# Four-layer recurrent and cross-attention kernel: another interleaving of two tiles, with the large products cut into segments

**Profiler page.** How to read it: one execution, slowest core, us unless ns; L and a number is a source line. 1 busy time by engine, 2 the same in 40 slices (tenths; PEclk the granted TensorE clock), 3 DMA queues, 4 the chain that set the end, 5 groups by cost and what they waited for, 6 DMA issues and landing times.

```text
span 2707.3 us, 44369 instructions
## 1 busy us (share of the span) xinstructions
PE 2334.9 (86%) x15364; PEld 1548.1 (57%) x15364; DVE 1343.0 (50%) x2579; ACT 1193.9 (44%) x2492; POOL 832.1 (31%) x651
## 2 busy tenths in 40 slices
PE   4688988888888898988899888888988899888878
PEld 3356555565566555655565556555655565556645
DVE  2464454546545464454546545464454645545443
ACT  2344434445444444444445444444444444444343
POOL 3242241323313342242323313332142422423222
PEclk8699999999999999999999999999999999999999
DMA  6000000000000000000000000000000000000000
GB/s 171 13 5 5 17 5 17 1 10 12 5 17 5 12 6 5 17 5 15 3 5 17 5 17 1 13 9 5 17 5 13 5 5 17 5 17 1 5 1 5
DMA packets 82574, 34.76 MB, mean 13 GB/s; under 512 B 61892, under 2 KB 81640, under 8 KB 82408
## 3 DMA queue, kind: packets, MB, share of 16 engines
q1 hardware_dynamic: 80676, 30.85, 4.5%
q10 hardware_dynamic: 1732, 1.27, 0.2%
HBM read 27.91 MB, written 4.19 MB: 12 GB/s over the span
## 4 chain that ended last, share of the span: by engine, by line
PE 49%; issue 25%; DVE 17%; ACT 5%; POOL 4%; DVEq 0%; POOLq 0%; ACTq 0%
PE bank L1032 19%; PE bank L1374 5%; DVE mx L1636 4%; PE bank L1295 3%; PE bank L1085 3%; PE bank L1184 3%; PE bank L1257 3%; DVE probs L1640 3%; DVE scan L1575 2%; PE bank L1407 2%; PE bank L1317 2%; DVE scan L1568 2%; PE bank L1054 2%; POOL b_tok L660 1%; DVE sx L1515 1%
## 5 line engine op out<-in xcount | busy, mean ns | idle before, releaser
L700 POOL TENSOR_TENSOR arena<-arena,head 128x512 f32<-128x512 f32 (+1 forms) x224 | 351.1, 1593 | 673.5 <-ACT arena L775 380.7
L898 ACT ACTIVATE probs<-probs 128x512 f32<-128x512 f32 x320 | 201.4, 629 | 371.4 <-DVE probs L1640 371.1
L1636 DVE TENSOR_REDUCE mx<-bank 128x8 f32<-128x512 f32 (+1 forms) x320 | 219.2, 685 | 139.4 <-PE bank L1257 84.5
L1184 PEld LDWEIGHTS bank<-ident,probs 128*128 128x128 f32 x1280 | 146.2, 144 | 234.9 <-issue 114.2
L775 ACT ACTIVATE probsT<-bank 128x512 f32<-128x512 f32 x320 | 188.5, 589 | 182.7 <-PE bank L1184 181.5
L1184 PE MATMUL bank<-ident,probs 128*128 128x128 f32 x1280 | 211.3, 289 | 50.1 <-ACT probs L898 26.1
L1640 DVE TENSOR_TENSOR probs<-bank,mx 128x512 f32<-128x512 f32 x320 | 221.1, 691 | 19.1
L1627 DVE TENSOR_TENSOR b_tok<-bank,b_tok 128x512 f32<-128x512 f32 x64 | 44.2, 691 | 374.8 <-PE bank L1374 279.2
L675 POOL TENSOR_TENSOR scan<-scan,rT 128x512 f32<-128x512 f32 x128 | 188.8, 1494 | 120.5 <-DVE scan L1575 120.5
L1295 PE MATMUL bank<-arena,qT 128*64 128x512 f32 x768 | 207.1, 618 | 0.0
L754 ACT ACT_TABLE_LOAD x131 | 168.1, 1283 | 14.6 <-issue 12.3
(11 more groups left out here) (232 smaller groups left out, 4374.1 us busy)
## 6 DMA issues: line engine op xcount, KB each, us to landing
Kaug<-in_mask_Bx1xSxS_ff SPq DMA_DIRECT2D x64, 128.0 KB, 2.7
x_tok<-in_x SPq DMA_DIRECT2D x16, 256.0 KB, 2.7
ctx_tok<-in_ctx SPq DMA_DIRECT2D x16, 256.0 KB, 2.7
out<-b_tok SPq DMA_DIRECT2D x16, 256.0 KB, 2.2
m_w<-in_L_xattn_mlp_w SPq DMA_DIRECT2D x2, 1024.0 KB
fc_w<-in_L_xattn_fc_w SPq DMA_DIRECT2D x1, 1024.0 KB
proj_w<-in_L_xattn_proj_w SPq DMA_DIRECT2D x1, 1024.0 KB
crow<-in_ctx SPq DMA_DIRECT2D x32, 4.0 KB
```

The source lines that it names most:

```text
L700: pool.tensor_tensor(dst, src[:, None, :].to_broadcast([P, CH, n_keys]), head16[:, :, None].to_broadcast([P, CH, n_keys]), ALU.mult)\
L898: act.activation(slot, slot, ACT.Exp).then_inc(sig[f"exp{layer}"], 1)
L1184: ins = pe.transpose(bank("T", layer, n)[:, m * P:(m + 1) * P], probs[n % 3][:, m * P:(m + 1) * P], ident[:])
L1636: dve.tensor_reduce(top, scores, AX, ALU.max).then_inc(sig["vector_step_x"], own_x.one())
```

**Old kernel.**

| | before |
|---|---|
| median of 3 runs | 2715.45 us (2715.39 to 2717.19) |
| the profiled execution | 2709.05 us, span 2707.3 us, mean granted TensorE clock 0.956 |
| TensorE (PE) busy | 2334.9 us, 86% of the span |
| VectorE (DVE) busy | 1343.0 us, 50% |
| ScalarE (ACT) busy | 1193.9 us, 44% |
| GpSimd (POOL) busy | 832.1 us, 31% |
| the chain of waits that ended last | PE 49%, issue 25%, DVE 17%, ACT 5%, POOL 4% |

**Task.**

```python
def _L0(x, state, ...):
    xn = _ln(x, ln1_w, ln1_b)
    sx = _token_shift(xn, state[:, i1])
    xxx = jnp.tanh((xn + sx * maa_x) @ maa_w1).reshape(b, l, 5, 1, EXTRA_MAA)
    xxx = jnp.matmul(xxx, maa_w2).reshape(b, l, 5, E)
    x5 = xn[:, :, None] + sx[:, :, None] * (maa_stack + xxx)
    w = jnp.exp(-jnp.exp(time_decay + jnp.tanh(x5[:, :, 1] @ decay_w1) @ decay_w2))
    r, k, v = x5[:, :, 3] @ Wr.T, x5[:, :, 0] @ Wk.T, x5[:, :, 2] @ Wv.T   # as (b, l, H=32, S=8)
    g = jax.nn.silu(x5[:, :, 4] @ Wg.T)
    def step(s, rkvw):
        r_t, k_t, v_t, w_t = rkvw
        a = k_t[:, :, :, None] * v_t[:, :, None, :]
        out = jnp.einsum('bhk,bhkd->bhd', r_t, u * a + s)
        return (a + w_t[:, :, :, None] * s, out)
    _, outs = jax.lax.scan(step, s0, xs)
    ...
    att = ((a4 - m) * jax.lax.rsqrt(var + EPS)).reshape(b, l, E) * gn_w + gn_b   # a4: att by head of 8
    x = x + att * g @ Wo.T
    xn2 = _ln(x, ln2_w, ln2_b)
    sx2 = _token_shift(xn2, state[:, i0])
    rr = jax.nn.sigmoid((xn2 + sx2 * ffn_maa_r) @ ffn_Wr.T)
    kk = jnp.square(jax.nn.relu((xn2 + sx2 * ffn_maa_k) @ ffn_Wk.T))
    return x + rr * (kk @ ffn_Wv.T)

def _L2(hidden_states, encoder_hidden_states, mask, ...):
    ...                                     # attention of 16 heads of 16, cproj, residual
    y = layer_norm(hidden, ln2_w, ln2_b)
    y = jax.nn.gelu(y @ fc_w + fc_b, approximate=True)
    return residual + (y @ proj_w + proj_b)

def _L3(x, latents, attention_mask, ...):
    h = jnp.concatenate([x, latents], axis=1)
    ...                                     # attention of 16 heads over the 128 rows of h, out_w, residual
    out = rmsnorm(attn_out, postnorm_w)
    return jax.nn.gelu(out @ mlp_w1 + mlp_b1) @ mlp_w2 + mlp_b2 + residual

x = _L0(x, ctx, ...)
x = _L1(x, ctx, mask, ...)
x = _L2(x, ctx, mask, ...)
x = _L3(ctx, x, mask, ...)
```

**Patch.** The products fc, proj, m1 and m2 become four segments each. The v and r products (`y_proj 2`) and the g product (`y_proj 3`) move into attention 2. The four scan rounds (`y_rep`, `y_p`, `y_col`) and the bonus product move from in and before attention 2 to behind it, between the parts of fc and proj and on to the start of attention 3. The group norm and the Wo product (`y_mean`, `y_var`, `y_gate`, `y_wo`) move into attention 3, the steps behind them later in it, and the kv product behind the first part of m1. Every product and every elementwise operation is the same as before.

```diff
 ORDER = [
     "x_turn2", "y_norm", "x_qkv1", "y_turn", *steps_of(1, 0, 1), "y_shift", *steps_of(1, 2, 3), "y_maa",
     *steps_of(1, 4, 4), "y_x5 0", *steps_of(1, 5, 5), "y_x5 1", *steps_of(1, 6, 6), "y_x5 2", *steps_of(1, 7, 7),
     "y_proj 0", "y_x5 3", *steps_of(1, 8, 9), "y_x5 4", *steps_of(1, 10, 11), "x_half1", *steps_of(1, 12, 12),
-    "y_proj 1", *steps_of(1, 13, 13), "x_out1", "y_proj 2", "x_kv2", "x_turn3", "y_rep 0", "x_q2", "y_proj 3",
-    *steps_of(2, 0, 1), "y_rep 1", "y_p 0", *steps_of(2, 2, 3), "y_col 0", "y_rep 2", "y_p 1", *steps_of(2, 4, 4),
-    "y_col 1", "y_rep 3", *steps_of(2, 5, 6), "y_p 2", *steps_of(2, 7, 7), "y_bonus", *steps_of(2, 8, 8), "x_half2",
-    "x_out2", "y_p 3", "y_col 2", "y_col 3", "x_turn4", "y_mean", "x_fc", "y_var", "x_proj", "y_gate", "x_kc3",
-    "x_turn5", "y_wo", "x_qkv3", *steps_of(3, 0, 2), "y_turn2", *steps_of(3, 3, 4), "y_mix_k", *steps_of(3, 5, 6),
-    "y_mix_r", *steps_of(3, 7, 11), "x_half3", *steps_of(3, 12, 13), "x_out3", "y_rk", "x_turn6", "y_kv", "x_m1",
-    "x_m2",
+    "y_proj 1", *steps_of(1, 13, 13), "x_out1", "x_kv2", "x_turn3", "x_q2",
+    *steps_of(2, 0, 1), "y_proj 2", *steps_of(2, 2, 3), "y_proj 3", *steps_of(2, 4, 8), "x_half2",
+    "x_out2", "y_rep 0", "y_bonus", "x_turn4", "x_fc 0", "y_p 0", "x_fc 1", "y_rep 1", "x_fc 2", "y_col 0",
+    "x_fc 3", "y_p 1", "x_proj 0", "y_rep 2", "x_proj 1", "y_col 1", "x_proj 2", "y_p 2", "x_proj 3", "y_rep 3",
+    "x_kc3", "y_col 2", "x_turn5", "x_qkv3", "y_p 3", *steps_of(3, 0, 0), "y_col 3", *steps_of(3, 1, 1), "y_mean",
+    *steps_of(3, 2, 3), "y_var", *steps_of(3, 4, 5), "y_gate", *steps_of(3, 6, 6), "y_wo", *steps_of(3, 7, 9),
+    "y_turn2", *steps_of(3, 10, 11), "y_mix_k", "x_half3", *steps_of(3, 12, 13), "y_mix_r", "x_out3", "y_rk",
+    "x_turn6", "x_m1 0", "y_kv", *parts_of("x_m1", 1, 3), *parts_of("x_m2"),
 ]
...
-            def x_fc(j):
-                pe.wait_ge(*taken(j, "xn4T"))
-                hidden(j, "fc", fc_w)
...
+            def hidden(j, name, w, k):
+                pe.wait_ge(*spare(j, name, k))
+                for e in range(MH):
+                    m = MH * k + e
+                    ins = columns(bank(name, k)[:, e * T:(e + 1) * T], lambda c: w[:, c, m * P:(m + 1) * P],
+                                  lambda c: xT[:, c])
+                ins.then_inc(fills(name, k), 1)
+
+            def x_fc(j, k):
+                if k == 0:
+                    pe.wait_ge(*taken(j, "xn4T"))
+                hidden(j, "fc", fc_w, k)
+
+            def mlp_product(j, name, w, hidden_of, part):
+
+                if part == 0:
+                    pe.wait_ge(*spare(j, name))
+                p, first = part // 2, part % 2 * MI // 2
+                for m in range(first, first + MI // 2):
+                    if p == 0 and m % MH == 0:
+                        pe.wait_ge(*taken(j, hidden_of, m // MH))
+                    ins = pe.matmul(bank(name)[:, p * E:(p + 1) * E], hT[:, m, p * P:(p + 1) * P], w[:, m],
+                                    start=m == 0, stop=m == MI - 1)
+                if part == 3:
+                    ins.then_inc(fills(name), 1)
```

More of the change, by code:

```diff
@@ L75, in steps_of, with parts_of @@
     return [f"x_att{layer} {s}" for s in range(first, last + 1)]
+def parts_of(segment, first=0, last=3):
+    return [f"{segment} {k}" for k in range(first, last + 1)]
 ORDER = [
@@ L141, in psum_plan @@
         "x_half2": [("cproj",)],
-        "x_turn4": [("xn4T",)], "x_fc": [("fc", m) for m in range(MI // MH)], "x_proj": [("proj",)],
+        "x_turn4": [("xn4T",)], **{f"x_fc {m}": [("fc", m)] for m in range(MI // MH)}, "x_proj 0": [("proj",)],
         "x_turn5": [("x5T",)], "x_kc3": [("k3", c) for c in range(C)], "x_qkv3": [("q3",)] + [("v3", p) for p in range(NP)],
-        "x_half3": [("out3",)], "x_turn6": [("xn6T",)], "x_m1": [("m1", m) for m in range(MI // MH)], "x_m2": [("m2",)],
+        "x_half3": [("out3",)], "x_turn6": [("xn6T",)], **{f"x_m1 {m}": [("m1", m)] for m in range(MI // MH)}, "x_m2 0": [("m2",)],
         "y_turn": [("crow",), ("xn1T",)], "y_maa": [("maa",)], **{f"y_x5 {n}": [("x5", m)] for n, (m, _) in enumerate(MIX)},
@@ L160, in psum_plan @@
         else:
-            if kind == "x_m2":
+            if segment == "x_m2 0":
                 turn["x"] += 2
@@ L718, in x_att2 @@
                         key_block(2, n + 2, L)
-            def x_fc(j):
+            def x_fc(j, k):
+                if k > 0:
+                    return
                 pool.wait_ge(sig["z_ready_x"], nth(j, "z_ready_x", 3 * NP))
@@ L960, in x_turn4, with hidden, x_fc @@
                 per_chunk(j, ("xn4T",), lambda c: xT[:, c], lambda c: dict(bias=col(2, "ln2_b", c), scale=col(2, "ln2_w", c)))
-            def hidden(j, name, bias):
+            def hidden(j, name, bias, k):
                 table(GELU_TANH)
[L964 to L973, removed]
+                act.wait_ge(*full(j, name, k))
+                for e in range(MH):
+                    m = MH * k + e
+                    ins = act.activation(hT[:, m], bank(name, k)[:, e * T:(e + 1) * T], ACT.Gelu_apprx_tanh,
+                                         bias=bias[:, m:m + 1])
+                ins.then_inc(drains(name, k), 1)
+            def x_fc(j, k):
+                hidden(j, "fc", fc_b, k)
             def x_turn5(j):
@@ L991, in x_turn6, with x_m1 @@
                 per_chunk(j, ("xn6T",), lambda c: xT[:, c], lambda c: dict(scale=col(3, "postnorm_w", c)))
-            def x_m1(j):
-                hidden(j, "m1", m1_b)
+            def x_m1(j, k):
+                hidden(j, "m1", m1_b, k)
             run(act, {"y_norm": y_norm, "y_wo": y_wo, "x_out1": x_out1, "x_out2": x_out2, "x_out3": x_out3, "y_turn": y_turn, "y_maa": y_maa, "y_proj": y_proj, "y_rep": y_rep, "y_mean": y_mean,
@@ L1367, in mlp_product @@
[L1367 to L1376, removed]
@@ L1378, in x_proj, with x_fc @@
-            def x_proj(j):
-                mlp_product(j, "proj", proj_w, "fc")
+            def hidden(j, name, w, k):
+                pe.wait_ge(*spare(j, name, k))
+                for e in range(MH):
+                    m = MH * k + e
+                    ins = columns(bank(name, k)[:, e * T:(e + 1) * T], lambda c: w[:, c, m * P:(m + 1) * P],
+                                  lambda c: xT[:, c])
+                ins.then_inc(fills(name, k), 1)
+            def x_fc(j, k):
+                if k == 0:
+                    pe.wait_ge(*taken(j, "xn4T"))
+                hidden(j, "fc", fc_w, k)
@@ L1382, in x_turn5, with x_proj @@
+            def x_proj(j, part):
+                mlp_product(j, "proj", proj_w, "fc", part)
             def x_turn5(j):
@@ L1439, in x_turn6, with x_m1, x_m2 @@
                 turn(j, "xn6T", z_tok)
[L1441 to L1446, removed]
+            def x_m1(j, k):
+                if k == 0:
+                    pe.wait_ge(*taken(j, "xn6T"))
+                hidden(j, "m1", m1_w, k)
+            def x_m2(j, part):
+                mlp_product(j, "m2", m2_w, "m1", part)
             run(pe, {"y_turn": y_turn, "y_maa": y_maa, "y_x5": y_x5, "y_proj": y_proj, "y_bonus": y_bonus, "y_rep": y_rep,
@@ L1683, in x_out2, with x_proj @@
                 norm(j, b_tok, z_tok, "x", 3, EPS5)
-            def x_proj(j):
-                add_product(j, "proj", b_tok, 3)
+            def x_proj(j, part):
+                if part == 3:
+                    add_product(j, "proj", b_tok, 3)
             def x_qkv3(j):
@@ L1705, in x_out3, with x_m2 @@
                 norm(j, c_tok, z_tok, "x", 4, EPS6, rms=True)
-            def x_m2(j):
-                add_product(j, "m2", b_tok, 5)
+            def x_m2(j, part):
+                if part == 3:
+                    add_product(j, "m2", b_tok, 5)
             run(dve, {"y_norm": y_norm, "y_shift": y_shift, "y_x5": y_x5, "y_proj": y_proj, "y_bonus": y_bonus,
```

**Forecast.** The prediction took TensorE's idle time in a 162.5 us tile as all the change can alter. Its terms, -5 + 2 + 4.5 - 1 = +0.5 us a tile, times 15, gave about 8 us more: 2723 us, range 2675 to 2770.

**Outcome.** The kernel now needs 8.4% more time.

The changed kernel takes 2938.99 us (median of 4 runs, 2930.21 to 2956.65) against 2715.42 us: a ratio of 1.0836 with a 95% interval of 1.0776 to 1.0896. The prediction was 2723 us. The profiled execution took 2930.21 us with a span of 2928.5 us.

What follows compares the result with a forecast made beforehand.

Steps and rivals of the forecast that it cites:

- likeliest case: Whole kernel: slower, about 8 us more, 2723 us; chance of slower 0.47.
- Attention 2 and the products ahead of it: Around attention 2: scan rounds gone, v, r, g products as filling, two norms uncovered; about 5 us less idle a tile.
- Rounds around fc: Feed-forward stage: rounds mostly fit, but the bonus product waits for its bank; about 2 us more idle a tile.
- Group norm in attention 3: Attention 3: group norm steps cross four engines, with queues behind key blocks; 4 to 5 us more idle a tile.
- kv behind the first m1 product: At m1: kv behind the first m1 segment hides most of its 1.7 us wait, about 1 us less idle.
- The added table load: Attention 3: the group norm's reciprocal root adds a table load, within the 4 to 5 us more idle time.
- The strongest case for the other side: Attention 3: softmax chain has slack, moved products fill its gaps; 2.5 us a tile saved, 2678 us; chance of faster 0.40.

**Why the prediction was wrong.**

The forecast was 2723 us, 8 us slower than before, with a range up to 2770 us. The direction of the likeliest case was right; the size was off by a factor of nearly 30: 2939 us was measured, 223 us slower.

**The main cause.** The change takes products of the recurrent stream (layer 0) away from places where they filled TensorE's waits, and puts most of them where they fill none or make new ones, so that TensorE's waits are longer and more; and on this kernel a wait costs twice, as idle time and by the low clock behind it. Of the 221 us that the span grew, 81 us are idle time and 141 us are the same 15364 matmuls taking longer. Time at half clock rose from 9.7 to 25.9 us a loop step, and 10.1 us of that is in attention 3, which had none. That this is a cause and not a companion is shown by the changed kernel with 30 products a tile that nobody reads put into its waits: with 13 us more work a tile for TensorE it took 2816 us instead of 2939 us (by the ratios 131 us less), and low clock fell to 7.9 us a tile. What remains, a ratio of 1.0355 or 96 us, stands with less low clock than before the change; it is idle time and those unread products, together 124 us more than the idle time before. Part of it is dead work that overran the waits, so that kernel gives an upper bound for what the waits alone cost.

**The step that failed.** The prediction summed idle time alone: -5 around attention 2, +2 around fc, +4.5 in attention 3, -1 at the kv product, +0.5 us a tile in all. It quoted a granted clock of 0.94 in attention 2 from the rows and gave the clock no term, as if the work that moves always took the same time. By the traces the idle time grew by 5.2 us a tile, not 0.5 us, and the clock was the larger term. Term by term:

- *Attention 2 and the products ahead of it, -5 us idle.* Mis-sized: -2.6 us in attention 2 and +2.3 us in the keys, values and queries ahead of it, -0.3 us together. The reading of attention 2 was right: VectorE's scan rounds made the waits, and without them it is busy 8.2 us of 20.5 us. But the v, r and g products were then counted as filling for waits that had gone with the rounds, while they left two norms and two drains (ScalarE's copies out of PSUM) uncovered. With these products put back ahead of attention 2 in the changed kernel, it took 2856 us instead of 2939 us, and attention 2 idled 1.9 us without any filling.
- *Rounds around fc, +2 us idle.* About right: +2.4 us, 1.7 us in the norm ahead of fc and 0.7 us in the fc stage. The wait of the bonus product for its bank is there at 2.9 us, behind the norm. But the norm's stretch also has 4.0 us of low clock a tile, after 1.2 us. The share of the rounds is the difference between two kernels, one with only the group norm and kv part of the change (ratio 1.0443) and one with the whole change but v, r, g ahead of attention 2 (1.0572): 1.3%, some 35 us.
- *Group norm in attention 3, +4.5 us idle.* The mechanism was right and the size rather high, +3.0 us: Wo waits 1.45 us for the gate, the last sum over the state 1.11 us for GpSimd behind its key blocks, block 7's transposes 1.76 us because the norm behind Wo holds VectorE. But idle time was the wrong measure of it, since attention 3 also runs 10.1 us a tile at low clock. The kernel with this part and the kv move alone (the order of before up to layer 3's inputs, the changed order behind) took 2826 us, 4.4% slower, over half of the loss, half of it idle time (56 us) and half longer matmuls (57 us). Attention 3 became 7.7 us a tile longer, and the products moved into it hardly shortened the stages that they left: the fc stage took 26.3 instead of 26.6 us, with its waits uncovered and more low clock (3.8 instead of 1.1 us). With unread products in the waits of that kernel the fc stage took 24.4 us.
- *kv behind the first m1 product, -1 us.* Wrong: the stage's idle time did not fall (2.2 to 2.3 us). The wait of kv for GpSimd (1.72 us) had also covered the drain of m1's input; now the first m1 product waits 1.82 us for that drain, and it runs at half clock for the most part, 3.40 us for eight matmuls, where eight kv matmuls took 1.99 us.
- *The added table load.* There, 146 instead of 131 loads of 1283 ns; no run here separates its part. The Trainium skill ("ScalarE: Activation LUTs", section What ACT_TABLE_LOAD costs) gives the same 1283 ns.

The strongest case for the other side, that the moved products would fill gaps of attention 3 for a gain to 2678 us, did not come: attention 3 idled 8.0 us a tile instead of 5.0 us.

**What stays open.** How the loss divides between clock and chain depends on the form: of the changed kernel's span 141 of 221 us are longer matmuls, of the kernel with the group norm part alone 57 of 113 us. Unread products in the waits gave back over half of the loss in the first and 1.9 of 4.4% in the second, where they overran the waits. Why attention 3 of the changed kernel has 3.4 us of low clock in most loop steps and 20.5 us in five of 13, with the same order of work, was not tested, nor why the kernel with the group norm part alone never had more than 6.8 us there. Nor was the position of single segments in attention 3, and the move of kv was not run apart from that of the group norm.

**What to carry to other kernels.**

When a reordering is costed on an engine that is near its limit, count for every moved product what it covered where it stood: a product that filled a wait may hardly shorten the stage that it leaves (0.3 us here for about 2.6 us of products), and it lengthens the new one if that has no wait of the right kind. Give TensorE's clock a term of its own: read the granted clock by stage and the mean of one matmul, and ask of each new wait which products stand behind it. Dead products put into the waits, sized by their measured duration, are a sharp test of how much of a loss is clock; too many of them hide the answer.

**What the runs showed of the hardware.**

- More work made the kernel faster: 30 unread products a tile, 13 us, took the time from 2939 to 2816 us, through the granted clock (mean 0.918 to 0.971). Time at the low clock fell by 317 us, and the same products took 156 us less, half of it.
- Sixty-two of them, 27 us a tile, took the mean clock to 0.986 and the time to 2951 us, no less than with none: what the clock gave back went into the overrun.
- One wait does not tell its clock. Before, kv stood behind 1.72 us of waiting at full clock (eight matmuls in 1.99 us, and no low clock in that stage in 13 loop steps); after, the first m1 product stood behind 1.82 us of it, and the low clock set in as it ran (3.40 us, and 2.88 to 3.47 us in 14 of 15 steps). What TensorE did earlier, in attention 3, differs between the two, and no run here says which part of it counts.
- Nor does the same schedule tell it. Attention 3 of the changed kernel took 37.4 us with 3.4 us at low clock in most loop steps and 44 us with 20.5 us at low clock in five of 13, in one execution and with no more idle time (7.6 us against 8.2 us).
- The changed kernel spreads more from run to run, 2930.21 to 2956.65 us at mean granted clocks of 0.918 to 0.905, than the one before (2708.94 to 2717.19 us).
